# Phase one of a two-layer graph kernel: a new order of the instructions on TensorE and ScalarE

## What was changed

In the pass of tile t, TensorE now turns and counts tile t + 1 behind the first three sets of rows of tile t, where the third count and the fourth turn stood between the fourth and the sixth, and does its keys behind the fourth, fifth, sixth and eighth set. ScalarE makes the signs of tile t + 2 behind the copy of the third count (`take_Q(t + 1, 2)`), where they stood behind that of the second. `turn_counts` writes into the PSUM bank of the group's pieces (`p_grp`) and no longer into that of the keys, so the wait of `pack_all` for `slots_known` goes, and waits that guard `p_grp` are added. `make_Wh` moves to the end of the pass. The arithmetic is the same.

```diff
--- before.py
+++ after.py
@@ -595,17 +595,17 @@
                     take_Q(t + 1, 1)
                 if q == 2 and g >= 2:
                     norm(g - 2)
+                if more:
+                    take_T(t + 1, 3)
+                    take_Q(t + 1, 2)
                 if t + 2 < T:
                     take_sign(t + 2)
                 if q == 3 and g >= 2:
                     copy_t(g - 2)
                 if more:
-                    take_T(t + 1, 3)
-                    take_Q(t + 1, 2)
+                    take_Q(t + 1, 3)
                 if q == 1 and g >= 2:
                     root(g - 2)
-                if more:
-                    take_Q(t + 1, 3)
                 if q == 2 and g >= 2:
                     copy_h2T(g - 2)
                 if q == 3 and g >= 2:
@@ -712,8 +712,6 @@
                 if k == 0:
                     if t:
                         pe.wait_ge(counted, t)
-                    if t % GR == 1 and t >= GR:
-                        pe.wait_ge(slots_known, t // GR)
                     pe.matmul(p_key[:, 0:KEYS], ident_b[:], group_b[:], start=True, stop=False, skip_group_check=True)
                 for j in range(k * TS, (k + 1) * TS):
                     pe.matmul(keys_of(j), maskT[:, t % 2, j, :], pack_b[:, 0, :], start=False, stop=False, skip_group_check=True)
@@ -738,16 +736,19 @@
                 last.then_inc(first_ready, 1)
 
             def turn_counts(g):
+
                 pe.wait_ge(pooling, len(POOL) * g + POOL.index("numbered") + 1)
-                pe.wait_ge(counted, min(GR * (g + 1) + 1, T))
-                pe.matmul(p_key[0:1, KEYS:KEYS + P], n_shared[:, g:g + 1], ident[:], start=True, stop=True).then_inc(most_turned, 1)
+                if g >= 2:
+                    pe.wait_ge(grp_copied, 4 * (g - 1))
+                elif g == 0:
+                    pe.wait_ge(bound_ready, 1)
+                pe.matmul(p_grp[0:1, 0:P], n_shared[:, g:g + 1], ident[:], start=True, stop=True).then_inc(most_turned, 1)
 
             def turn_h2(g):
                 pe.wait_ge(h2_ready, g + 1)
                 if g:
                     pe.wait_ge(grp_copied, 4 * g)
-                else:
-                    pe.wait_ge(bound_ready, 1)
+                pe.wait_ge(slots_known, min(g + 2, NG))
                 for q in range(GR):
                     last = pe.transpose(p_grp[:, q * P:(q + 1) * P], h2[:, q, :], ident[:])
                 last.then_inc(grp_mm, 1)
@@ -800,48 +801,47 @@
                     rows_of_first(t, 0)
                 if more:
                     find_first(t + 1, 0)
+                    turn_signs(t + 1, 2)
                 if q == 3 and g >= 2:
                     make_s(g - 2)
                 if t:
                     rows_of_first(t, 1)
                 if more:
-                    turn_signs(t + 1, 2)
                     find_first(t + 1, 1)
+                    turn_signs(t + 1, 3)
                 rows_of_first(t, 2)
+                if more:
+                    find_first(t + 1, 2)
                 rows_of_first(t, 3)
                 if q == 0 and g >= 1:
                     turn_counts(g - 1)
-                if more:
-                    turn_signs(t + 1, 3)
-                if q == 3 and g >= 2:
-                    make_t(g - 2)
-                rows_of_first(t, 4)
-                if more:
-                    find_first(t + 1, 2)
-                rows_of_first(t, 5)
                 if more:
                     pack_all(t + 1, 0)
                     pack_all(t + 1, 1)
                     pack_first(t + 1, 0)
                     pack_first(t + 1, 1)
+                if q == 3 and g >= 2:
+                    make_t(g - 2)
+                rows_of_first(t, 4)
+                if more:
+                    find_first(t + 1, 3)
+                    pack_all(t + 1, 2)
+                    pack_all(t + 1, 3)
+                rows_of_first(t, 5)
+                if more:
+                    pack_first(t + 1, 2)
                 if q == 2 and g >= 2:
                     turn_h2(g - 2)
-                if q == 3 and g >= 2:
-                    make_Wh(g - 2)
                 rows_of_first(t, 6)
-                if more:
-                    find_first(t + 1, 3)
                 if t + 2 < T:
                     turn_signs(t + 2, 0)
-                if more:
-                    pack_all(t + 1, 2)
-                    pack_all(t + 1, 3)
-                    pack_first(t + 1, 2)
                 rows_of_first(t, 7)
                 if t + 2 < T:
                     turn_signs(t + 2, 1)
                 if more:
                     pack_first(t + 1, 3)
+                if q == 3 and g >= 2:
+                    make_Wh(g - 2)
             turn_counts(NG - 1)
 
             def attend(s, j):
@@ -1099,7 +1099,7 @@
 
             def most_rows(g):
                 dve.wait_ge(most_turned, g + 1)
-                V.tensor_reduce(n_most[:], p_key[0:1, KEYS:KEYS + P], axis=X, op=ALU.max).then_inc(slots_known, 1)
+                V.tensor_reduce(n_most[:], p_grp[0:1, 0:P], axis=X, op=ALU.max).then_inc(slots_known, 1)
 
             def slots(g):
                 dve.wait_ge(slots_known, g + 1)
```

## What the kernel has to compute

```python
h = relu(layernorm(x))
x = x + where(any neighbour, max over neighbours j of h[j], 0)      # per row of adj
h = relu(layernorm(x))
Wh = h @ W
e = leaky_relu(Wh @ a[:128] + (Wh @ a[128:]).T, 0.2)
x = x + elu(softmax(where(adj > 0, e, -9e15), axis=1) @ Wh)
```

## Where the time went without the edit

| | before |
|---|---|
| median of three runs | 759.5 us |
| the profiled execution's own time | 760.74 us |
| its span | 759.0 us |
| PE busy | 643.8 us (85%) |
| DVE busy | 617.6 us (81%) |
| ACT busy | 439.1 us (58%) |
| POOL busy | 329.2 us (43%) |
| mean granted TensorE clock, of full speed | 0.965 |

### One profiled run, no edit

The page is one execution under the profiler, slowest core; times in us unless marked ns, Lnnn a source line. Parts: engine busy times, 40 slices in busy tenths (PEclk is TensorE's granted clock), DMA queues, the critical chain, the costliest instruction groups (busy, mean ns, idle before and its releaser), DMA issues.

```text
span 759.0 us, 21382 instructions
## 1 busy us (share of the span) xinstructions
PE 643.8 (85%) x8679; PEld 580.8 (77%) x8679; DVE 617.6 (81%) x1878; ACT 439.1 (58%) x527; POOL 329.2 (43%) x343
## 2 busy tenths in 40 slices
PE   0689898888988988898898888597989989998992
PEld 0468777767867776777777777597989989998992
DVE  5966688988989989979989899998559759759764
ACT  4888898878889989979889892632120020002001
POOL 5006567576576675676666666610022004005000
PEclk9999999999999999999999999799999999999996
DMA  9865748739648567549575555700050051000001
GB/s 321 268 237 195 250 152 336 264 112 336 241 158 324 206 213 287 193 154 348 202 263 216 211 179 186 261 12 1 1 222 28 2 219 31 1 1 29 1 1 30
DMA packets 35607, 127.07 MB, mean 167 GB/s; under 512 B 6144, under 2 KB 18688, under 8 KB 31408
## 3 DMA queue, kind: packets, MB, share of 16 engines
q1 hardware_dynamic: 23328, 105.52, 37.3%
q0 software_dynamic: 9056, 18.56, 8.1%
q10 hardware_dynamic: 3120, 1.57, 0.7%
HBM read 104.60 MB, written 21.04 MB: 166 GB/s over the span
## 4 chain that ended last, share of the span: by engine, by line
PE 51%; DVE 30%; ACT 15%; issue 3%; DMA 1%; DVEq 0%; ACTq 0%
PE psB L851 14%; PE psA L851 13%; PE psB L736 9%; DVE acc L982 7%; ACT arena L472 6%; DVE row_max L1140 4%; DVE weights L1305 4%; PE psA L705 4%; PE psA L695 4%; ACT arena L485 3%; ACT arena L479 3%; PE psB L719 3%; PE psB L724 2%; DVE acc L1121 2%; DVE acc L979 2%
## 5 line engine op out<-in xcount | busy, mean ns | idle before, releaser
L424 POOL DMA_INDIRECT G<-h_rows,idx x256 | 261.8, 1023 | 181.1 <-issue 107.7
L736 PE MATMUL psB<-h,arena 128*128 128x128 bf16 x3072 | 217.4, 222 | 32.3 <-DVE acc L982 31.3
L736 PEld LDWEIGHTS psB<-h,arena 128*128 128x128 fp8e4 x3072 | 184.1, 99 | 68.7 <-DVE acc L982 48.6
L1305 DVE SCALAR_TENSOR_TENSOR weights<-r_all,lam,arena 128x1024 f32<-128x1024 f32 x128 | 176.7, 1407 | 41.1 <-PE psA L851 21.5
L982 DVE TENSOR_TENSOR acc<-acc,psB 128x512 f32<-128x512 f32 x224 | 152.5, 681 | 56.4 <-PE psB L736 54.8
L485 ACT ACTIVATE arena<-psA 128x1024 fp8e4<-128x1024 f32 x128 | 131.2, 1025 | 49.0 <-PE psA L705 48.9
L479 ACT ACTIVATE arena<-psA 128x1024 fp8e4<-128x1024 bf16 x128 | 129.7, 1025 | 12.6 <-PE psA L695 11.4
L851 PE MATMUL psA<-Whg,weights 128*128 128x129 f32 x1024 | 124.7, 286 | 11.6 <-DVE weights L1305 11.6
L851 PEld LDWEIGHTS psA<-Whg,weights 128*128 128x128 f32 x1024 | 123.2, 202 | 13.5 <-issue 13.1
L851 PE MATMUL psB<-Whg,weights 128*128 128x129 f32 x1024 | 118.4, 280 | 5.5 <-DVE weights L1305 5.5
L851 PEld LDWEIGHTS psB<-Whg,weights 128*128 128x128 f32 x1024 | 117.9, 196 | 6.0 <-issue 5.5
(11 more groups left out here) (160 smaller groups left out, 595.9 us busy)
## 6 DMA issues: line engine op xcount, KB each, us to landing
arena<-in_adj SPq DMA_DIRECT2D x32, 2048.0 KB
maskT_rows<-arena SPq DMA_DIRECT2D x32, 512.0 KB
arena<-maskT_rows SPq DMA_DIRECT2D x4, 4096.0 KB, 14.6
G<-h_rows,idx POOLq DMA_INDIRECT x256
x_sb<-in_x SPq DMA_DIRECT2D x4, 512.0 KB, 6.3
h_rows<-r_all ACTq DMA_DIRECT2D x3, 512.0 KB, 8.3
out<-h SPq DMA_DIRECT2D x3, 512.0 KB, 3.2
h_rows<-r_all SPq DMA_DIRECT2D x1, 512.0 KB, 3.8
```

The costliest lines, as they stand in the source:

```text
L424: pool.indirect_dma_start(own_rows[:, b, k, :], None, h_ext, bass.IndirectOffsetOnAxis(ap=idx[:, b, k:k + 1], axis=0), bounds_check=N + P ...
L736: last = pe.matmul(p_G[c % 2][:, s * P:(s + 1) * P], first[:, t % 2, j, :], h3[:, j, part, :], start=part == 0, stop=part == 2)
L1305: V.scalar_tensor_tensor(weights[:, n % WB, :].rearrange("p (i r) -> p i r", i=SB), r_all[:, SP_ROWS * s:SP_ROWS * (s + 1)].rearrange("p ( ...
```

## On the chip

Faster: a run takes 3.6% less time than it did.

The changed kernel takes 732.44 us, the median of four runs (728.91 to 734.71), against 759.68 us: a ratio of 0.964, 95% interval 0.9614 to 0.9665. The forecast was 740 us, between 727 and 757.

A forecast was written before the change was run, and what follows sets the result against it. The prediction took the order of waits among VectorE, TensorE and ScalarE as the bound. It counted half of VectorE's wait, 0.67 us a tile over about 29 tiles, as 19 us gained, giving 740 us, 8 times in 10 between 727 and 757.

The forecast's parts named there:

- What bounds a tile is the order in which the three wait for one another.: Steady part of phase one: no engine is full; a 13.6 us tile is set by VectorE, TensorE and ScalarE waiting.
- The four waits named: Phase one, 300 us: VectorE for rows 29.6 us, ScalarE for counts 32.8, TensorE for a rows buffer 23.4, group's count 6.2.
- Counts reach ScalarE earlier, and the fourth count has the whole sign pass to be ready in.: Phase one: ScalarE copies three counts, not two, before the 3.6 us sign pass, during which the fourth can become ready.
- half of VectorE's wait: Phase one: half of VectorE's wait for rows counted as gained, 0.67 us a tile over about 29 tiles, 19 us.
- the two-buffer exchange between TensorE and VectorE stays: Rows buffers in phase one: this exchange remains, so only half of VectorE's wait is counted; all would give 39 us.
- The wait for the group's count: 0.28 us a tile.: TensorE ahead of the keys: its wait for the group's largest count, 0.28 us a tile, goes away.
- The bound that is left is DVE's 12.2 us.: Phase one after the change: VectorE's work of 12.2 us a tile bounds it, with ScalarE's 11.9 us beside it.
- `make_Wh` at the end of a pass can hold ScalarE about a microsecond once a group.: End of a pass: `make_Wh` and its copy can hold ScalarE for about a microsecond once a group.
- The strongest way to a slower time: Late sign pass: the first turn of tile t + 2 holds TensorE and VectorE; half a microsecond a tile gives 774 us.

## Afterwards

### Why the prediction was right, and where it was not

**The main cause.** The gain is in the order in which TensorE, ScalarE and VectorE wait for one another in phase one, and its main part needs both halves of the new order. With the early turns and counts and the later sign pass alone, keys and the group's count as before, the kernel took 744.08 us against 759.27 (ratio 0.9803): 2.0 of the 3.6% in all. With the group's count moved out of the keys' bank as well it took 738.71 us (0.971), and with the keys' earlier places, the whole change, 732.44 us (0.964). One half without the other is a loss: the later sign pass with TensorE's old order took 802.4 us, the changed kernel with the sign pass put back to its early place 828.25 us or more (at a mean granted clock of TensorE of 0.932, against 0.969 in the changed kernel, so not all of it is waiting). So the place of the sign pass is not worth anything as such; it has to fit to what TensorE has ready by then.

**Step by step.**

1. *"What bounds a tile is the order in which the three wait for one another."* Shown. VectorE's work stayed at about 12.2 us a tile, and the tile went from 13.75 to 12.71 us. The four waits named fell, in the 300 us from 100 to 400: ScalarE's for counts from 32.8 to 4.8 us, VectorE's for rows from 29.6 to 7.9, TensorE's for a rows buffer from 23.4 to 7.5, the keys' for the group's count from 6.2 to none.
2. *Counts reach ScalarE earlier, and the fourth count has the whole sign pass to be ready in.* Shown: TensorE's counts stood 2.6 us in these 300 for copies of earlier counts, and 45.9 us with the sign pass put back ahead of the third count's copy, where in one pass the sixth set of rows started 4.66 us after the start of the fifth. "Behind the first three sets of rows" is true of the first three counts; the fourth moved from behind the seventh set to behind the fifth.
3. *The sum: half of VectorE's wait, 0.67 us a tile over 29 tiles, 19 us.* This term was mis-sized. VectorE's wait fell by 1.03 us a tile, three quarters of that wait, over 31 intervals between tiles: 32 us in the two profiled executions, 27.2 us by the medians. The reason given for the half, that the two-buffer exchange between TensorE and VectorE stays, did not bear: with the same two buffers the wait fell to 0.33 us a tile. That 740 us came as near as it did has some luck in it: the turns, counts and sign pass by themselves gave 15 us, less than the 19 counted, and the group's count and the keys' places, which the sum did not price, brought the other 12.
4. *The wait for the group's count: 0.28 us a tile.* The prediction had this price as TensorE's own idle time, about 9 us over 32 tiles, and without a reason did not add it to the sum. Taken out of the kernel before, with nothing else moved, it gave 751.19 us, 10 us by its ratio of 0.9867 (8 to 12 by its interval), so it was worth about its full price: the trace before shows one stall of 1.24 us on TensorE followed by 0.82 us of idle VectorE.
5. *"The bound that is left is DVE's 12.2 us."* This holds in part. The tile came within 0.5 us of it, with VectorE busy 96% of the 300 us. But VectorE does not set the time alone: one more instruction of 0.42 us on it in each of 32 tiles, 11 to 13 us of work, cost 3.9 us by the medians, between nothing and some 8 us. What holds the rest was not isolated; TensorE and ScalarE still wait for each other: TensorE's counts stand 7.3 us in 300 for copies on ScalarE, ScalarE 7.8 us for turns and counts. The Trainium skill, on the page "Perfetto Trace Analysis", section "Identifying the Most-Contended Engine", uses occupancy, the time an engine spends executing, to identify the bottleneck engine, and asks for other measures on TensorE. By occupancy that is VectorE here, and the measured 3.9 us agrees with it only in part.
6. *`make_Wh` at the end of a pass can hold ScalarE about a microsecond once a group.* Too small: ScalarE stood 14.3 us in five such waits, 2.9 us each on average. What of this the time bears was not isolated.
7. *The strongest way to a slower time: the sign pass ends late and the first turn holds TensorE.* In the changed kernel it hardly occurs, 0.4 us in 300 at the turns' weight loads. It does occur where the sign pass is moved in the kernel before and TensorE's order stays: 13.6 us in 300, and 802.4 us in all.

Not separated: how much of the 2.0% is due to the moved `make_Wh`, which went along with TensorE's new order in every run. TensorE's new order without the later sign pass was measured only with the keys and the group's count moved as well.

### What to carry to other kernels

Where three engines are each near 90% busy and none is full, read the waits of each for the others, not the busy shares: a delay that shows as a wait on one engine and then on the next is a matter of order, and here removing such delays gave back three quarters of the time for which the busiest engine stood. A long instruction (here 3.6 us of signs) did best behind what another engine needed next, and only when the other engine's order moved with it; one half of the change without the other cost 6 to 9%. A wait that came only once a group was worth about its full length here; it stood on the engine that feeds the two others.

### What the runs showed of the hardware

With the sign pass put back to its early place, TensorE stood 2.55 us for ScalarE ahead of its fourth count in one pass of the profiled execution, and the twelve matmuls of a set of rows behind that stall took 1.44 us where those ahead of it took 0.83. The granted clock was 1.00 from 320 to 324 us, ahead of the stall, 0.50 from 327 to 330 us, behind it, and 1.00 again from 333 to 338 us. So TensorE's work behind the stall ran at the lower of its two levels (1.2 and 2.4 GHz). The mean granted clock was 0.86 from 100 to 400 us, against 1.00 in the changed kernel; over the whole span it was 0.889, and 0.932 in the shortest execution, against 0.969 in the changed kernel. So behind such a stall the same work took TensorE longer, on top of the time for which it stood. The Trainium skill's page "TensorE: Matmul & The Clock Gate", Part 1, says that the default state is throttled and that activity releases the throttle; these rows agree.
